# Seven more bf16 filler products on TensorE at the end of an attention loop

## The edit

Seven fillers are added in TensorE's list. In rounds p = 6 and p = 7 of the loop two stand behind `turn(p)`, into banks 3 and 4. Behind the loop one stands behind each of `softmax_turn(0)`, `softmax_turn(1)` and `softmax_turn(2)`, into bank 7. Nothing else is changed.

```diff
--- before.py
+++ after.py
@@ -1331,6 +1331,8 @@
                     if p + 2 < NP:
                         scores(p + 2)
                     turn(p)
+                    if p >= 6:
+                        keep_busy(p - 3, 2)
                     if p == 3:
                         pe.wait_ge(s["vx_ready"], 2)
                         pe.wait_ge(s["vx2_ready"], 2)
@@ -1361,11 +1363,14 @@
             weigh(NP - 1)
             table_turn(1)
             softmax_turn(0)
+            keep_busy(7, 1)
             table_turn(2)
             softmax_turn(1)
+            keep_busy(7, 1)
             pe.wait_ge(s["o_ready"], 12)
             table_turn(3)
             softmax_turn(2)
+            keep_busy(7, 1)
 
 
             def centre(name, g):
```

## The program it belongs to

```python
attn = jax.nn.softmax(jnp.einsum('bhqd,bhkd->bhqk', q, k) * scale, axis=-1)
attn = attn + rel_bias[None]
out = jnp.einsum('bhqk,bhkd->bhqd', attn, v)
mu = jnp.mean(out, axis=-1, keepdims=True)
var = jnp.var(out, axis=-1, keepdims=True)
out = (out - mu) * jax.lax.rsqrt(var + LN_EPS) * ln_gamma + ln_beta
h = h + out
```

## The kernel as it stood

| what | us |
|---|---|
| median of 3 runs (lowest, highest) | 103.47 (103.35, 104.17) |
| the profiled execution's own time | 104.51 |
| its span, first to last instruction | 102.7 |
| TensorE busy with products | 90.8 |
| VectorE busy | 67.3 |
| ScalarE busy | 57.2 |
| GpSimd busy | 20.2 |
| mean granted clock of TensorE, as a share of full | 0.935 |

### Profiler output for the unedited kernel

One profiled execution on the slowest core, in us unless ns is written; L12 is line 12 of the kernel. 1 busy time (PEld: TensorE's weight loads), 2 busy tenths in 40 slices (PEclk: granted clock), 3 DMA queues, 4 the chain that ended last, 5 costly groups with the idle time before them and its releaser, 6 DMA issues.

```text
span 102.7 us, 1623 instructions
## 1 busy us (share of the span) xinstructions
PE 90.8 (88%) x530; PEld 59.2 (58%) x530; DVE 67.3 (66%) x222; ACT 57.2 (56%) x126; POOL 20.2 (20%) x33
## 2 busy tenths in 40 slices
PE   4999899979699999999899799998898989998900
PEld 1686568949466669765688699653353323323700
DVE  0491881874679976659999808324963599998660
ACT  0445497873945863630877111339979997777000
POOL 7000000002130973004055300000007700000430
PEclk9999999999999999999999955559999999999985
DMA  3929992000000000000000000000000000000034
GB/s 54 314 61 371 324 400 88 10 0 0 0 0 3 0 0 6 0 0 0 0 0 6 0 0 0 0 0 3 0 0 0 0 0 0 0 0 6 0 137 171
DMA packets 2855, 5.02 MB, mean 49 GB/s; under 512 B 576, under 2 KB 2080, under 8 KB 2848
## 3 DMA queue, kind: packets, MB, share of 16 engines
q1 hardware_dynamic: 2272, 4.40, 12.4%
q10 hardware_dynamic: 576, 0.53, 1.5%
HBM read 4.14 MB, written 0.79 MB: 48 GB/s over the span
## 4 chain that ended last, share of the span: by engine, by line
PE 45%; DVE 30%; ACT 13%; issue 6%; POOL 2%; DVEq 1%; ACTq 0%; POOLq 0%
DVE cur L966 5%; DVE top L963 4%; ACT rstd L344 4%; ACT rstd L347 4%; PE bank L1271 4%; PE bank L1252 3%; PE bank L1305 3%; PE bank L1008 3%; DVE mx L828 3%; PE bank L1016 3%; PE bank L1467 3%; PE bank L1378 3%; PE bank L1383 2%; ACT zq L549 2%; PE bank L1212 2%
## 5 line engine op out<-in xcount | busy, mean ns | idle before, releaser
L471 ACT ACTIVATE e<-e_in 128x512 f32<-128x512 f32 x8 | 5.0, 629 | 8.4 <-DVE e_in L834 8.4
L587 ACT ACTIVATE k_h<-bank,ffw 128x386 f32<-128x386 f32 x16 | 8.3, 580 | 2.2 <-PE bank L1418 1.9
L1252 PE MATMUL bank<-k_h,q_bd 128*128 128x512 f32 x16 | 8.3, 611 | 0.5 <-DVE e_in L834 0.5
L1271 PEld LDWEIGHTS bank<-vx,eT 128*128 128x128 f32 x64 | 8.1, 197 | 1.0 <-ACT vx L463 0.8
L1383 PE MATMUL bank<-zq,same 128*128 128x386 f32 x16 | 7.5, 552 | 1.1 <-ACT zq L549 1.1
L1271 PE MATMUL bank<-vx,eT 128*128 128x36 f32 x64 | 8.4, 279 | 0.0
L324 POOL TENSOR_TENSOR xh<-x,h 128x386 f32<-128x386 f32 x4 | 4.0, 1002 | 20.7 <-DVE x L940 20.6
L1418 PE MATMUL bank<-x,ffw 64*128 64x386 f32 x32 | 7.4, 535 | 0.5 <-ACT k_h L587 0.5
L828 DVE TENSOR_REDUCE mx<-bank 128x8 f32<-128x512 f32 x8 | 5.5, 684 | 2.4 <-ACT s_cls L456 1.2
L317 POOL TENSOR_TENSOR tb<-tb,cterm 128x512 f32<-128x512 f32 (+1 forms) x4 | 5.1, 1265 | 9.8 <-ACT tb L478 9.8
L296 POOL TENSOR_SCALAR xTm<-xT,xclsT 128x256 f32<-128x256 f32 x2 | 1.9, 926 | 26.1 <-DVE xT L729 26.1
(11 more groups left out here) (203 smaller groups left out, 211.9 us busy)
## 6 DMA issues: line engine op xcount, KB each, us to landing
out<-zq SPq DMA_DIRECT2D x4, 193.0 KB, 2.3
toep<-toeplitz SPq DMA_DIRECT2D x1, 642.0 KB, 4.1
vx<-vx_start SPq DMA_DIRECT2D x1, 576.0 KB, 6.7
q_bd<-nothing SPq DMA_DIRECT2D x1, 512.0 KB, 5.7
o<-nothing SPq DMA_DIRECT2D x1, 512.0 KB, 7.5
ptm<-patches_tm ACTq DMA_DIRECT2D x2, 192.0 KB, 3.4
ptm<-patches_tm SPq DMA_DIRECT2D x2, 192.0 KB, 3.7
atw<-attw SPq DMA_DIRECT2D x1, 352.0 KB, 3.0
```

The costliest lines, as they stand in the source:

```text
L587: act.activation(gl[:, 2 * (m % SLOTS) + t, :], bank[UB[m % 2][t]][:, 0:GC], ACT.Gelu_apprx_tanh, bias=b1[:, m % 2:m % 2 + 1]).then_inc(s[ ...
L1252: pe.matmul(bank[3 + p % 2][:, :], q_bd[:, p, :], k_h[:, :, 64 * p:64 * p + 64], start=True, stop=True).then_inc(s["s_psum"], 1)
L1271: last = pe.matmul(bank[k][:, c:c + 36], eT[:, p % 2, b, :], vx[:, p, b].rearrange("p a c -> p (a c)"), start=True, stop=True)
```

## Expected

TensorE at half clock for 10.24 us was taken as the bound; 5.12 saved less 0.66 for three fillers gives 4.46, and 104.51 - 4.46 = 100.05, taken as 100.0 us, range 98.8 to 103.4.

## Timing with the edit

The edit saved 3.2% of the run time.

The changed kernel takes 100.55 us in the median of 4 executions (99.74 to 101.27), the kernel before 103.54 (103.35 to 104.17, 4 executions with the one added in the same comparison). The ratio is 0.9675, with a 95% interval of 0.9599 to 0.9751. The profiled execution took 99.74 us, its span 98.0.

A forecast was written before the change was run, and what follows sets the result against it.

The forecast's parts named there:

- the likeliest case: TensorE's clock stays full through the former dip; time 98.8 to 101.0 us, chance 0.62.
- The bound: From 58.67 to 68.91 us TensorE at half speed sets the end; a held clock makes those 10.24 us take 5.12.
- The four loop fillers cost nothing: Fillers of rounds 6 and 7 lie in idle time before the table turn's GpSimd wait; cost 0, at most 0.2 us.
- The three turn fillers: Between the softmax turns, on TensorE's own chain; counted in full at 0.66 us, true price 0.33.
- what is late next: After the last weighing, TensorE still leads VectorE's sums and last normalising, by 1.13, 0.67 and 0.33 us.
- The rest moves as a block: Behind the first variance (64.51 us) the work is ScalarE's chain as before and moves as a block.
- Profile or median: Median lies 1.04 us below the profiled 104.51: a shorter slow stretch gives 100.05, profiling cost gives 99.0; 100.0 taken.
- sign of being wrong: A first table turn after the last weighing that starts later than 57.7 us would show the forecast wrong.
- The open link: Whether seven fillers hold TensorE's clock by filling short idles in the stretch before the fall and between the turns.
- Rival 3: The dip belongs to the profiled execution alone; timed runs gain nothing and pay 0.33, 103.8 us; chance 0.08.
- Rivals 1 and 2: 1: clock falls anyway at about 58.7 us, 104.8 to 105.83, chance 0.13; 2: later or shorter fall, chance 0.17.
- rival 2: The clock's fall is later or shorter; half the dip left gives 102.3 us, otherwise 101.5 to 103; chance 0.17.

The follow-up runs named there:

- e5: Changed kernel with only the two fillers of round 7 kept, the other five taken out; 100.48 us (100.33 to 100.66), all four executions held the clock.
- e4: The kernel before once more, with no edit, to see the clock of several executions; 104.06 us (103.38 to 104.92), all four fell.
- e1: Changed kernel with the three fillers behind the softmax turns taken out, the four of rounds 6 and 7 kept; 100.62 us (100.23 to 101.24).
- e11: The changed kernel again, with no edit; 100.65 us (100.04 to 101.27), ten of ten executions held the clock.
- e3: Changed kernel with each of the seven fillers made two float32 transposes of the identity instead of one bf16 product; 100.49 us (100.09 to 100.92).
- e2: Changed kernel with the four fillers of rounds 6 and 7 taken out, the three behind the softmax turns kept; 102.40 us (101.18 to 104.90).
- e8: Changed kernel with only the four loop fillers kept, and the older filler ahead of the last weighing also taken out; 100.73 us (100.03 to 103.67).

## Review

### Why the prediction was right

**Forecast 100.0, measured 100.55; the clock held**, as the likeliest case said. Step by step:

- *The bound.* The mechanism was right: TensorE at half speed set the end, and with the clock held the first L344 came 4.29 us earlier, 4.20 of it in the measure, where the forecast had 4.46. But two terms of that 4.46 were too large, the clock's by 0.76 us and the three turn fillers' by 0.50, and they nearly cancel, which is luck. The clock alone was to be worth 5.12 us, half of 10.24; it is worth 11.42 - 7.06 = 4.36 (e5), or 0.43 us for each microsecond at half, and 0.40 by e4 (6.8 us at half give 9.81). Not every piece halves: the softmax turns of 0.90 us take 0.63 in e1, with 0.11 of waiting ahead of each.
- *The four loop fillers cost nothing.* Right: the wait for GpSimd shrank from 0.68 to 0.37 us and the first table turn did not move.
- *The three turn fillers.* Forecast 0.66 counted in full, 0.33 as their true price; measured 0.16 (e1). The term was over-sized because without them TensorE waits twice ahead of a softmax turn, by the code for ScalarE's copy. The list of what is late next had left that wait out and named VectorE instead, whose times it had right (second sum 62.82, measured 62.84) and for which TensorE does not wait in e1.
- *The rest moves as a block.* Right: VectorE's last addition (L997) starts at 93.87 instead of 98.16, 4.29 us earlier, just as L344. The stretch behind that start took 4.5 us before and 4.1 after (4.4 in e11, so it varies between executions). The sum had no gain there; the profiled execution took 99.74 us where it said 100.05.
- *Profile or median.* Of the two readings of the 1.04 us between them, a shorter slow stretch fits: e4 has executions of 103.4 us at a mean clock of 0.964 and of 104.7 to 104.9 at 0.938 or 0.939.
- *The half microsecond over the forecast.* Held executions of the changed kernel lie between 99.74 and 101.27. Its two profiles differ by 1.2 us in the span, of which 0.86 arise at the start, where TensorE reaches full speed sooner or later, none in the measure, and the rest behind the start of VectorE's last addition. The forecast was made from a profile whose first table turn came early (57.57), and so stands near the lower end of that spread; it had no term for it. For the same reason its sign of being wrong, a table turn later than 57.7, would have misled: held profiles have it at 58.19 (e5) and 58.34 (e11).
- *The open link.* The clock held in 14 of 14 executions. Of the rules weighed, the one that asks only for no long idle gaps (the Trainium skill, TensorE: Matmul & The Clock Gate, Why this matters for your kernels) would have left the fillers without effect; the runs are against it. The forecast's own reading, that the clock stayed behind 2.34 us of work and fell behind 2.23, is no rule either: 22 of 61 executions of the kernel before held with that same list of work. Its remark that table turns fill about a third of the stretch from 59.50 to 63.23 counts L1290 alone; with L1292 they fill 1.98 of 3.73 us, about half.
- *Rival 3* was set aside too firmly. "Each of them has most of the dip" fits the times of the runs it was said of, but not the kernel: 22 of 61 later executions held. That all four executions of the first comparison had times of fallen ones is luck; beside e1 to e3 the kernel before had a median of 101.12 us, and against that the change would have gained about 0.6%. What the change removes is the fall in the other 37, some 3.3 us each (the medians of the two groups are 104.39 and 101.06); where the clock holds anyway it neither gains nor costs anything that can be measured.
- *Rivals 1 and 2* did not occur in the changed kernel. The mechanism of rival 2, a shorter fall, is there in the profiles of e2 and e4, without the change's full set.

What stays open: It was not found why some executions of the kernel before hold the clock. Nor is it shown whether the work itself helps, or that the fillers push the weighing 0.28 us later, since no run delays it without work. Three executions (one of e8, two of the kernel before) took 103.67 to 104.26 us at a mean clock of 0.984 to 0.989. No profile of them exists, and their cause was not found. Of the four executions of the kernel before in the first comparison the clocks were not recorded; that they fell is read from their times.

### What to carry to other kernels

A single profile shows one execution; whether TensorE's clock falls in a thin stretch can differ between executions of one kernel, so read the clock of many before naming a price. Here the fillers that helped lie in the wait just ahead of the fall: two in that gap held the clock in 16 of 16 executions, two a round earlier in one of four, three behind it in two of four. In a wait they were free; on TensorE's own chain each cost 0.05 us while part of it filled waits (0.16 for three) and 0.19 us once these were full. And check by the time of like products whether the row of the granted clock covers the start.

### What the runs showed that was not expected

- The kernel before has two kinds of executions on the same chip, 99.88 to 101.36 us with the clock held and 103.22 to 105.16 with a fall, and the fall has more than one length (10.24 us in one profile, 6.8 in e2 and e4).
- In the three profiles with a fall it comes some 51 us after TensorE came up to full speed at the start, whatever instruction stands there (58.67, 58.99 and 60.12 us).
- With transposes as fillers four of four executions held (e3); as five of the eleven neighbours held too, that is a hint and no proof.
- TensorE does not reach full speed at the same place of the start in every execution; between two profiles of the changed kernel that moved the first table turn by 0.86 us (57.48 and 58.34), and the row of the granted clock reads 1.00 in both.
